# Linear attention, keys' pass: two heads' feature products on GpSimd, one copy of the keys on ScalarE

### What does this kernel compute?

```python
def _normalize(t):
    n = jnp.linalg.norm(t, axis=-1, keepdims=True)
    return t / jnp.maximum(n, EPS)
...
qkv = (x @ Wqkv.T + bqkv).reshape(B, N, 3, H, D)
...
v1 = jnp.concatenate([jnp.ones((B, H, N, 1), dtype=v.dtype), v], axis=-1)
kn = _normalize(k) * scale
vN = v1 / N
kv_mod = jnp.einsum('bhni,bhnj,bhne->bhije', kn, kn, vN)
kv = jnp.einsum('bhnd,bhne->bhde', kn, vN)
vsum = jnp.sum(vN, axis=-2)[:, :, None, :]
```

### What was edited?

Three things change in the keys' pass. The second feature instruction of VectorE makes two heads (4 and 5) instead of four, and GpSimd makes heads 6 and 7 by the same instruction. The copy of the normalised keys into `extra` is made by ScalarE. New semaphores order this: `spun` tells that `twice` is filled, `beside` that GpSimd's two heads are done, `doubled` that the copy is.

```diff
-        def pair_features(out, t, h0, h1):
+        def pair_features(out, t, h0, h1, eng=nc.vector):
...
-            return nc.vector.tensor_tensor(out, t[:, h0:h1, 0:D1].unsqueeze(2).to_broadcast((P, h1 - h0, PD - 1, D1)), window, ALU.mult)
+            return eng.tensor_tensor(out, t[:, h0:h1, 0:D1].unsqueeze(2).to_broadcast((P, h1 - h0, PD - 1, D1)), window, ALU.mult)
...
+                    beside.open(pool)
+
+                    def tile(turn):
+                        b = turn[1] % 2
+                        spun.wait(pool, turn, 1)
+                        summed.wait(pool, after(turn, -2), 2)
+                        pair_features(feat[:, b, 6:8].rearrange("p h (d c) -> p h d c", c=D1), twice[:, b], 6, 8, nc.gpsimd).then_inc(beside.sem, 1)
+
+                    turns(pool, 2 * PAIRS, tile)
+                    tile((None, NT - 1))
...
+                    def double(turn):
+                        b = turn[1] % 2
+                        spun.wait(act, turn, 1)
+                        summed.wait(act, after(turn, -2), 2)
+                        nc.scalar.activation(extra[:, b, :, 0:D1], twice[:, b, :, 0:D1], ACT.Copy).then_inc(doubled.sem, 1)
...
                     with act.Fori(0, PAIRS - 1) as i:
+                        double((i, 0))
                         norm((i, 1))
                         copy((i, 2), i * 2 + 2, 2)
+                        double((i, 1))
                         norm((i, 2))
...
                         featured.wait(pe, turn, n + 1)
+                        if n == 0:
+                            doubled.wait(pe, turn, 1)
                         for j in (2 * n, 2 * n + 1):
+                            if j == 3:
+                                beside.wait(pe, turn, 1)
...
                         chain(nc.vector.tensor_copy(twice[:, b, :, D1:], twice[:, b, :, 0:D1]))
-                        nc.vector.tensor_copy(extra[:, b, :, 0:D1], twice[:, b, :, 0:D1])
+                        dve.sem_inc(spun.sem, 1)
                         chain(nc.vector.tensor_tensor(extra[:, b, :, D1:2 * D1], twice[:, b, :, 0:D1], twice[:, b, :, D1 // 2:D1 // 2 + D1], ALU.mult))
...
-                        pair_features(feat[:, b, 4:8].rearrange("p h (d c) -> p h d c", c=D1), twice[:, b], 4, 8).then_inc(featured.sem, 1)
+                        pair_features(feat[:, b, 4:6].rearrange("p h (d c) -> p h d c", c=D1), twice[:, b], 4, 6).then_inc(featured.sem, 1)
```

More of the change, by code:

```diff
@@ L1617, in linear_phases @@
             featured, summed = Count(s2.sem("featured"), 2), Count(s2.sem("summed"), 2)
+            spun, beside, doubled = (Count(s2.sem(n), 1) for n in ("spun", "beside", "doubled"))
             cleared = s2.sem("cleared")
@@ L1637, in _ @@
                     nc.gpsimd.memset(coef[2 * D1:XW, 1:2], scale ** 4 / N).then_inc(made, 1)
+                    beside.open(pool)
[6 more added lines that the diff above has]
+                    tile((None, NT - 1))
                 @block.scalar
                 def _(act):
-                    for x in (copied, squared, roots):
+                    for x in (copied, squared, roots, doubled):
                         x.open(act)
+                    def double(turn):
[3 more added lines that the diff above has]
+                        nc.scalar.activation(extra[:, b, :, 0:D1], twice[:, b, :, 0:D1], ACT.Copy).then_inc(doubled.sem, 1)
                     def copy(turn, t, n):
@@ L1658, in _ @@
                     with act.Fori(0, PAIRS - 1) as i:
+                        double((i, 0))
                         norm((i, 1))
                         copy((i, 2), i * 2 + 2, 2)
+                        double((i, 1))
                         norm((i, 2))
+                    double((None, NT - 3))
                     norm((None, NT - 2))
                     copy((None, NT - 1), NT - 1, 1)
+                    double((None, NT - 2))
                     norm((None, NT - 1))
+                    double((None, NT - 1))
                 @block.tensor
@@ L1706, in _ @@
                 def _(dve):
-                    for x in (rowed, norms, featured):
+                    for x in (rowed, norms, featured, spun):
                         x.open(dve)
```

### What did one profiled run look like?

How to read it: one execution, slowest core, us unless ns; L and a number is a source line. 1 busy time by engine, 2 the same in 40 slices (tenths; PEclk the granted TensorE clock), 3 DMA queues, 4 the chain that set the end, 5 groups by cost and what they waited for, 6 DMA issues and landing times. The chain is left out here.

```text
span 9900.8 us, 159813 instructions
## 1 busy us (share of the span) xinstructions
PE 7916.6 (80%) x45913; PEld 5535.0 (56%) x45913; DVE 6613.6 (67%) x11194; ACT 2384.1 (24%) x5038; POOL 3184.4 (32%) x2993
## 2 busy tenths in 40 slices
PE   3288659999999979578866788888888888777595
PEld 3144358888888856225643455555555555455364
DVE  5346657777778943797763788888888888632222
ACT  3034311111110012113431233333333333221121
POOL 0400025555555610000010555555555555300202
PEclk6699869999999989899988899999999999889797
DMA  1100011111111120000003555555555555500222
GB/s 51 34 3 0 0 31 27 27 27 27 27 27 29 24 41 30 33 0 1 0 11 128 161 166 167 168 165 166 167 166 166 168 168 166 127 10 26 88 83 77
DMA packets 517745, 738.61 MB, mean 75 GB/s; under 512 B 169973, under 2 KB 373735, under 8 KB 515739
## 3 DMA queue, kind: packets, MB, share of 16 engines
q0 software_dynamic: 177856, 476.11, 18.0%
q1 hardware_dynamic: 339803, 261.44, 9.0%
HBM read 656.66 MB, written 81.72 MB: 75 GB/s over the span
## 5 line engine op out<-in xcount | busy, mean ns | idle before, releaser
L2408 POOL DMA_INDIRECT kept_XT<-ktable,edge_coli x1248 | 1298.9, 1041 | 1054.1 <-PE edge_pacc L2532 711.3
L1287 PE MATMUL gate_sums<-gate_pick,gate_wide 128*120 128x350 bf16 x9216 | 1406.4, 312 | 115.7 <-DVE gate_wide L1223 115.7
L1111 POOL DMA_INDIRECT gate_gs<-gate_stable,gate_idx x1024 | 1160.8, 1134 | 958.9 <-DVE gate_idx L1175 668.2
L1287 PEld LDWEIGHTS gate_sums<-gate_pick,gate_wide 128*120 128x120 bf16 x9216 | 1215.0, 133 | 284.3 <-issue 131.0
L2499 PE MATMUL edge_pq<-kept_X,edge_MT 128*128 x3312 | 964.8, 424 | 62.9 <-issue 33.7
L2532 PE MATMUL edge_pacc<-kept_XT,edge_M 128*128 128x264 f32 x2448 | 921.4, 464 | 0.0
L2609 ACT ACTIVATE sums_acc<-edge_pacc x1632 | 638.5, 391 | 1132.5 <-PE edge_pacc L2532 1112.4
L2499 PEld LDWEIGHTS edge_pq<-kept_X,edge_MT 128*128 128x128 f32 x3312 | 510.8, 192 | 481.8 <-issue 473.6
L2531 PE MATMUL edge_pacc<-edge_zb 128*128 128x264 bf16 x1632 | 488.6, 299 | 191.9 <-DVE kept_XT L2728 181.8
L2408 POOL DMA_INDIRECT edge_rest<-ktable,edge_coli x416 | 444.2, 1068 | 310.7 <-PE edge_pacc L2532 195.5
L2531 PEld LDWEIGHTS edge_pacc<-edge_zb 128*128 128x128 bf16 x1632 | 161.6, 99 | 650.4 <-issue 646.3
(11 more groups left out here) (576 smaller groups left out, 13860.3 us busy)
## 6 DMA issues: line engine op xcount, KB each, us to landing
edge_attr<-in_edge_attr SPq DMA_DIRECT2D x1664, 32.0 KB
gate_row<-gate_rows SPq DMA_DIRECT2D x130, 256.0 KB
edge_mask<-step_mask SPq DMA_DIRECT2D x824, 28.2 KB
kept_XT<-ktable,edge_coli POOLq DMA_INDIRECT x1248
gate_gs<-gate_stable,gate_idx POOLq DMA_INDIRECT x1024
kept_XT<-in_L_ffn_w SPq DMA_DIRECT2D x16, 1024.0 KB, 9.4
early_experts<-gate_y SPq DMA_DIRECT2D x49, 256.0 KB, 2.2
moe_ey<-early_experts SPq DMA_DIRECT2D x14, 896.0 KB, 6.6
```

The lines of the kernel that those rows point to most:

```text
L1111: nc.gpsimd.indirect_dma_start(gs[:, g[1] % 2, u, :], None, stable, bass.IndirectOffsetOnAxis(ap=idx[:, g[1] % 2, u:u + 1], axis=0)).then_ ...
L1287: last = nc.tensor.matmul(sums[0:RW, c, 0:RB], wide[:, g[1] % 2, r, u, :], pick[:, g[1] % 2, u, c * RB:(c + 1) * RB], start=False, stop=False)
L2408: nc.gpsimd.indirect_dma_start(kv(g, h)[:, n % HG, H1:], None, ktable, bass.IndirectOffsetOnAxis(ap=coli[:, g[1] % 2, n:n + 1], axis=0)).t ...
```

### What were the times without the change?

| what | value |
|---|---|
| median time of 3 runs | 9890.63 us (9890.49 to 9893.03) |
| profiled execution, its own time | 9902.5 us |
| span of its profile | 9900.8 us |
| granted TensorE clock, mean | 0.917 |
| TensorE busy over the span | 7916.6 us (80%) |
| VectorE busy | 6613.6 us (67%) |
| ScalarE busy | 2384.1 us (24%) |
| GpSimd busy | 3184.4 us (32%) |

### What did the forecast say?

VectorE was taken to bound the keys' pass at 8.59 us a tile; losing 2.03 us and saving 1.43 makes 0.6 us more per tile, 29 us over 49 tiles, 9920 us, range 9822 to 9955.

### Faster or slower?

Run time stayed within half a per cent, up by 0.34%.

The changed kernel takes 9925.91 us (median of 7 runs, 9923.81 to 9939.04) against 9890.63 us of the kernel before (7 runs, 9887.34 to 9902.38): a ratio of 1.0034, 95% interval 1.0023 to 1.0046. It is slower by some 35 us.

What follows compares the result with a forecast made beforehand.

Steps and rivals of the forecast that it cites:

- What bounds the pass: Keys' pass: VectorE sets the pace at 8.59 us a tile; TensorE waits for features, ScalarE is nearly idle.
- The main cause: Keys' pass: GpSimd's product gets in between VectorE's short and long products; the long one stands still, VectorE losing 2.03 us.
- The saving: VectorE, per tile: key copy (0.29 us) and half the second product (half of 2.29 us) go, 1.43 us in all.
- The loss: VectorE, per tile: loses 2.03 us, GpSimd's product of 1024 elements estimated at 1.93 us plus some 0.1 to start.
- The 0.1 us in it to start: GpSimd's product: some 0.1 us to start, added to 1.93 us for 1024 elements.
- The rival: Keys' pass: both products run side by side at full speed, 70 us come back, 9821 us; chance of faster 0.29.

### Why was the prediction right?

The forecast was that the kernel gets slower, because VectorE's long product stands still while GpSimd's runs. 9920 us were forecast and 9925.9 measured, against 9890.6 before.

**What bounds the pass.** The step was that VectorE sets the pace, with 8.59 us a tile, and that TensorE waits for it while ScalarE is nearly idle. In the 173 us read of the kernel before (us, then busy us and instructions of TensorE, its weight loads, VectorE, ScalarE and GpSimd, granted clock, DMA share, GB/s) VectorE was busy for 157.73, TensorE for 125.02 and ScalarE for 17.86:

```profile
4150.00:4323.00 173.00, 125.02 (x732) 43.08 (x730) 157.73 (x265) 17.86 (x50) 0.00 (x0) 1.00 0.00 0
```

It held: a tile of VectorE took 9.23 us after the change, and 49 times the 0.64 us more is 31 of the 35 us measured.

**The main cause.** The step was that GpSimd's product, which reads SBUF, gets in between VectorE's short product and its long one, both with two operands in SBUF, and that the long one stands still while it runs. When it was forecast no row showed this; it was the author's estimate. The runs show it. In the changed kernel GpSimd's product starts 0.06 us behind the short product (4233.89 against 4233.83) and 0.40 us before the long one (4234.29). VectorE's product of four heads (2048 elements a partition), itself unchanged, went from 2.29 to 4.07 us and ended 2.16 us after GpSimd's; this alone adds 1.78 us to a tile, more than the 1.15 us that the change takes off. With one operand of VectorE taken from PSUM and GpSimd's product left as it was, it took 2.29 us and the kernel 9863 us. With GpSimd only writing, for 2.06 us, it took 2.29 us and the kernel 9835 us. With GpSimd started after the long product, the long one took 2.29 us, and the next product of VectorE with two operands in SBUF stood instead (1.21 to 2.83 us; 9914 us in all). With ScalarE's copy alone, nothing stood and the kernel took 9884 us, no different from before. So the long product took 4.07 us beside a reading GpSimd and 2.29 us beside a writing one.

**The saving was put too high.** The forecast counted the whole copy of the keys (0.29 us) and half of VectorE's second product of four heads (1.14 us), 1.43 us a tile. From start to start the trace gives 0.09 and 1.06 us, 1.15 in all. The copy had filled a wait between two dependent instructions of VectorE, and most of its time stayed as that wait (0.16 us a tile is idle there now). VectorE's next instruction starts 2.19 us after the second product and not 2.29, and with half of the elements still 1.13 us after it, which is more than half.

**The loss was put too high as well.** The forecast took 2.03 us for GpSimd's product, all of it lost to VectorE. The 0.1 us in it to start was the author's estimate: no run shows that part of a product alone, and GpSimd's fills of one 32-bit number a partition took 0.10 us in the trace of before (98 to 101 ns). GpSimd took 2.11 us where it started behind the long product and 2.32 us in the changed kernel, so that term was 0.1 to 0.3 us short; but it started 0.40 us before the long product, during a shorter instruction, and the long product ended 0.13 us sooner after GpSimd's end than its own duration. VectorE lost 1.78 us (2.32 less 0.40 less 0.13 is 1.79). The two errors of some 0.3 us nearly cancel: +0.60 us a tile forecast, +0.64 found. The mechanism was foreseen; that the sum came so close was luck.

**The rival.** The rival was that both products run side by side and 70 us come back. That did not happen where VectorE read two operands from SBUF and GpSimd read it too (4.07 us for the long product). Where GpSimd only wrote, 54 us came back (9835 us), which is what the trace's saving of 1.15 us a tile makes in 49 tiles, 56 us: the price of the rival was also too good, mostly by the part of the copy that only filled a wait (0.20 us a tile, 10 us).

### What carries over to other kernels?

Before work of a busy VectorE is given to GpSimd, look at what VectorE does at that moment: here, taking 1.06 us of products off it cost 1.78 us, because both engines read SBUF and VectorE read two operands there. With one operand of VectorE in PSUM, or with GpSimd only writing, the same product ran alongside in its 2.29 us. In this profile the hold-up is not seen as idle time or as a wait (0.7 us in 21 tiles), but as a longer duration (4.07 us) of an instruction that nobody changed, ending about one normal duration after the other engine's (2.16 us, against 2.29).

### What did the runs show of the hardware?

That the long product stands wholly still had been the author's estimate; that the blocked instruction loses so exactly the other's time was not expected. It ended 0.13 us less than its own duration after GpSimd's end, both for the long product (2.14 to 2.16 us after it in 48 tiles, against 2.29) and, with GpSimd started behind the long one, for the short product (1.07 to 1.09 us in 48 tiles, against 1.21). Two products of half the length take 2 x 1.21 - 2.29 = 0.13 us more than one, so this is as much as the part of an instruction that does not go by its elements; that this part runs while it stands is a reading that fits and was not tested.

In these traces the one that starts second stands, and a short instruction stands too. In the last tile of the changed kernel GpSimd came 0.02 us before VectorE's short product of channels (two operands in SBUF, 0.43 us in the tiles before):

```profile
4491.85 2.09 POOL L1601 TENSOR_TENSOR kv_feat<-kv_twice 128x1024 f32<-128x1024 f32 x1 [6.62 <-DVEq L1745]
4491.87 2.35 DVE L1746 TENSOR_TENSOR kv_extra<-kv_twice 128x256 f32<-128x256 f32 x1 [0.16 <-DVE kv_twice L1744]
```

Now that one took 2.35 us and GpSimd only 2.09. In the tiles before, GpSimd came 0.06 us behind it and took 2.32 us. With GpSimd started behind the long product, GpSimd's in the last tile came 0.2 us after a product of VectorE with two operands in SBUF and took 3.01 us instead of 2.11.

TensorE's clock fell although the work of TensorE did not change. Stretches of the kernel after (us, then busy us and instructions of TensorE, its weight loads, VectorE, ScalarE and GpSimd, granted clock, DMA share, GB/s):

```profile
4234.30:4238.40 4.10, 0.89 (x3) 0.06 (x1) 4.10 (x2) 0.00 (x0) 1.91 (x1) 1.00 0.00 0
4238.40:4242.00 3.60, 3.52 (x14) 1.02 (x16) 2.99 (x8) 1.16 (x3) 0.00 (x0) 0.53 0.00 0
...
4247.60:4251.60 4.00, 3.96 (x32) 1.43 (x32) 3.36 (x9) 0.63 (x2) 0.00 (x0) 1.00 0.00 0
```

TensorE's first sums of three tiles, with its wait before them:

```profile
4238.48 1.92 PE L1715 MATMUL kv_pS<-kv_feat,kv_v 128*33 128x512 f32 x4 [3.30 <-DVE kv_feat L1601]
...
4247.64 1.05 PE L1715 MATMUL kv_pS<-kv_feat,kv_v 128*33 128x512 f32 x4 [1.53 <-DVE kv_feat L1601]
...
4256.93 1.05 PE L1715 MATMUL kv_pS<-kv_feat,kv_v 128*33 128x512 f32 x4 [3.29 <-DVE kv_feat L1601]
```

While VectorE stood, TensorE waited 3.30 us for features, and in the stretch behind that the granted clock was 0.53; the four matmuls of the first sums took 1.92 us there and 1.05 us in the next tile, where TensorE had waited 1.53 us and the clock was 1.00. The wait alone does not decide it: behind one of 3.29 us, a tile later, the four took 1.05 us and the clock was 1.00 (4256.90 to 4260.70). Of the 12 waits of over 3 us in 20 tiles six had slow sums directly behind them, of the 8 shorter ones none; what else it takes stays open. Over 20 tiles (4150 to 4338 us) the clock was 0.91, against 1.00 before (4150 to 4323 us). It cost next to nothing, as VectorE sets the pace: the tile with the low clock took 9.23 us, the next 9.21.
